# A fused patch-embedding, attention and expert kernel: three engines' period loops written out, and the settings at the start dealt out anew

## The chip, the cores and the metric

One core of a Trainium2 chip runs one launch. The metric is device time in microseconds (us); before the change it is 2317.34 us, the median of three runs (2316.63 to 2318.75). The engines are TensorE (PE in the profile; PEld its weight loads), VectorE (DVE), ScalarE (ACT), GpSimd (POOL) and SyncE (SP), which here only issues DMAs. Each engine runs a program of its own; semaphores order them.

## The reference

All of it is fp32, for 128 images of 224 x 224 and 128 texts of 77 tokens, width 192:

```
h   = concat(patches(x) @ W.T + b + pos,  txt)            # 196 + 77 = 273 tokens per image
n   = layernorm(h)[..., :96]
q   = cos(n) * cos(theta)                                 # 12 heads of 8
h   = h + softmax(q q^T / sqrt(8)) q @ W_combine.T
z   = layernorm(h) @ router_w + router_b                  # 4 experts
e   = argmax(z)
h   = h + (gelu(layernorm(h) @ w1[e] + b1[e]) @ w2[e] + b2[e])
```

## The kernel before

**Two stages.** The main stage handles images in pairs, one pair in a *period*: patches times W, layernorm, cosine, scores and softmax, values, W_combine, second layernorm, the choice of an expert, and a scatter of each token's row into a table sorted by expert. The tile stage then takes the table in tiles of 256 rows through the expert's two matrices and scatters the rows into the output.

**The main stage's order.** Each engine has a hand-written list of steps (`PE_ORDER`, `DVE_ORDER` and so on, L75 to L85) that it runs in every period; a step names an image relative to the period's pair, so that several pairs are under way at once. `do_period` runs a list once. TensorE runs all periods written out (`all_periods`, L154). VectorE, ScalarE, GpSimd and SyncE use `run_periods` (L161): the first periods (up to `LOOP_FROM`, 7) written out, then a hardware loop of 13 turns whose body has four periods, then the last ones written out. In the loop semaphore counts are worked out from the loop's register. The body of VectorE begins with `angle` (L721 to L734; L727 is its first instruction) and ends with `com0` (L787); that of ScalarE begins with exponentials (L610), that of SyncE with the moves of values (L431) and ends with the load of a piece of patches (L391).

**The router, folded.** The router's logits come out of the same matmuls as the embedding. `router_w` is centred by its own mean over the 192 features (a matmul with `ones_d`, L927, then a subtraction, `centred`, L653), and then W, pos and W_combine are multiplied by it (L933, L937, L940) to give four more columns of each; VectorE copies these behind the weights (L666 to L668). pos_T gets the bias b_T first (L650).

**The start.** SyncE issues eleven DMAs of constants in a row (L376 to L383), all on one semaphore. GpSimd makes 67 settings one after the other (L475 to L524), each waiting for the one before: small constants, large clears (`h`, `v` which lies in `w_sb`, `v_rest`, `qa_T`, `attn_T`, `o_T`, `rows`), token numbers in `rows` (L511 to L515), masks. TensorE waits for all 67 and for all eleven DMAs before its first matmul, SyncE waits for the 67 before it loads the first patches, ScalarE before cos(theta) (L588). VectorE adds the biases, subtracts the mean, bends theta into range, waits for the cosine, the settings and the folds, and copies. Then TensorE embeds the four patches that are left over of each image, for 32 images at a time (`make_corner`, L947), and the periods begin.

Of the kernel before, what the change touches and what calls it, by code (L numbers as in the profile page):

```python
# [9 lines left out]
ALU = mybir.AluOpType  # L10
# [5 lines left out]
D = 192  # L16
# [14 lines left out]
NQ, NH, DK = 96, 12, 8  # L31
# [10 lines left out]
NE = 4  # L42
# [9 lines left out]
TURN = 8  # L52
# [20 lines left out]
POOL_ORDER = ("rstd2:-4 rstd1:4 scatter:-4 scatter:-3").split()  # L73
# [27 lines left out]
LOOP_TURNS = (B // 2 - 4 - LOOP_FROM) // (TURN // 2)  # L101
# [32 lines left out]
class Tally:  # L134


    def __init__(self):
        self.count, self.per_loop, self.reg = 0, 0, None

    def now(self):  # L140
        return self.count if self.reg is None else self.reg * self.per_loop + self.count

    def add(self):
        self.count += 1
# [9 lines left out]
def all_periods(order, do):  # L154


    for p in range(FIRST, LAST + 1):
        do_period(p, None, order, do)


def run_periods(eng, order, do, links=None, per_period=0):  # L161


    for p in range(FIRST, LOOP_FROM):
        do_period(p, None, order, do)
    with eng.Fori(0, LOOP_TURNS) as j:
        if links:
            links.reg, links.per_loop, began = j, TURN // 2 * per_period, links.count
        for r in range(TURN // 2):
            do_period(LOOP_FROM + r, j, order, do)  # L170
    if links:
        assert links.count - began == links.per_loop, (links.count - began, links.per_loop)
        links.reg, links.count = None, began + LOOP_TURNS * links.per_loop
    for p in range(LOOP_FROM + TURN // 2 * LOOP_TURNS, LAST + 1):
        do_period(p, None, order, do)

# [57 lines left out]
def early_fusion_kernel(nc, pieces, corners, corner, txt, txt_T, w_patch, w_nat, b_patch, b_T, pos, pos_T, theta, w_combine,  # L234
                        w_com_nat, w_router, b_router, experts, sorted_rows, out):
    ctx = ExitStack()
    with ctx:
# [3 lines left out]
        def sem(name):  # L241
            return ctx.enter_context(nc.semaphore(name))


        w_patch_sb = sb("w_patch_sb", [128, KP, E4])
# [90 lines left out]
        pv_bank = ctx.enter_context(nc.psum_tensor("pv_bank", [128, 512], f32))  # L336
        job_banks = [ctx.enter_context(nc.psum_tensor(f"job_bank{n}", [128, 512], f32)) for n in range(3)]

        consts_loaded, consts_made, theta_cos, consts_ready = (
            sem("consts_loaded"), sem("consts_made"), sem("theta_cos"), sem("consts_ready"))  # L340
        x_loaded = [sem(f"x_loaded{s}") for s in range(X_SLOTS)]
# [24 lines left out]
            sem("ffn2_done"), sem("summed"), sem("out_ready"))  # L366
        dve_chain, pool_chain = sem("dve_chain"), sem("pool_chain")

        N_CONST_DMAS = 11
        N_MADE = 67  # L370

        block = ctx.enter_context(nc.Block())

        @block.sync
        def _(sp):
            for dst, src in ((w_router_sb[:], w_router), (w_nat_sb, w_nat), (w_com_nat_sb[:], w_com_nat),  # L376
                             (pos_T_sb[:], pos_T), (b_T_sb[:], b_T),
                             (w_patch_sb[:, :, 0:D], w_patch), (pos_sb[:, :, 0:D], pos),
                             (b_patch_sb[:], b_patch.partition_broadcast(128)),
                             (normed[:, 0, :], theta.partition_broadcast(128)),  # L380
                             (w_combine_sb[:, 0:D], w_combine),
                             (b_router_sb[:], b_router.partition_broadcast(128))):
                sp.dma_start(dst, src).then_inc(consts_loaded, 16)  # L383
# [19 lines left out]
            def store_corners(first, end):  # L403
                for c in range(first, end):
                    sp.wait_ge(corner_ready, c + 1)
                    sp.dma_start(corner[32 * c:32 * c + 32].rearrange("b r e -> (b r) e"),
                                 corner_rows[:, E4 * c:E4 * c + E4]).then_inc(corner_stored, 16)
                sp.wait_ge(corner_stored, 16 * end)

            def load_texts(img):  # L410
                if img.reg is None and img.base == 0:
                    store_corners(0, 1)
                if img.reg is None and img.base == 4 and CORNER_TILES > 1:
                    store_corners(1, CORNER_TILES)
                if img.back(4).exists:
                    sp.wait_ge(done["patchA"], img.pairs(1, -1))
                sp.dma_start(txt_T_sb[:, img.pair_two], txt_T[img.pairs(1)]).then_inc(txt_T_loaded[img.pair_two], 16)
                if img.back(H_SLOTS).exists:
                    sp.wait_ge(read[ADDED_LAST], img.n(1, 2 - H_SLOTS))
                for x in range(2):  # L420
                    s, b = img.h_slot + x, img.n(1, x)
                    sp.dma_start(h[TEXT_AT[x], s, 1, 0:D], txt[b, 0:HALF, :]).then_inc(txt_loaded[s], 16)
                    sp.dma_start(h[CORNER:REST, s, 2, 0:D], txt[b, HALF:TX, :]).then_inc(txt_loaded[s], 16)
                    sp.dma_start(h[0:CORNER, s, 2, :], corner[b]).then_inc(txt_loaded[s], 16)
# [13 lines left out]
                    sp.dma_start(h[TEXT_AT[x], s, 1, D:E4], txt_score[0:HALF, img.pair_two, x]).then_inc(txt_scored[s], 16)  # L438
                    sp.dma_start(h[CORNER:REST, s, 2, D:E4], txt_score[HALF:TX, img.pair_two, x]).then_inc(txt_scored[s], 16)

            sp.wait_ge(consts_made, N_MADE)
            do = {"loadA": load_a, "loadB": load_b, "texts": load_texts, "vrest": move_values, "tscore": move_scores}
            run_periods(sp, SP_ORDER, lambda step, img, p: do[step](img))

# [21 lines left out]
        @block.gpsimd  # L466
        def _(pool):
            made = [0]

            def make(ins):  # L470
                made[0] += 1
                ins.then_inc(consts_made, 1)
                pool.wait_ge(consts_made, made[0])
# [11 lines left out]
                make(pool.memset(order[:, :, 0:NT - 1, e], float(NE - e)))  # L485
                make(pool.memset(order[0:REST, :, NT - 1, e], float(NE - e)))
            make(pool.memset(onehot[:], 0.0))
            make(pool.memset(attn_T[:], 0.0))
            make(pool.memset(h[:], 0.0))
            make(pool.memset(v.rearrange("p s t h x -> p (s t h) x"), 0.0))  # L490
            make(pool.memset(v.rearrange("p s t h x -> p (s t h) x")[:, :, DK], 1.0))
            make(pool.memset(v_rest[:], 0.0))
            make(pool.memset(qa_T[:], 0.0))
            make(pool.memset(ones_d[:], 1.0 / D))
            make(pool.memset(o_T[:], 1.0))
            make(pool.memset(rows[:], 0.0))
            make(pool.memset(pad_rows[:], 0.0))
            make(pool.memset(hidden[96:97], 1.0))
            make(pool.iota(stride[:], [[0, 1]], base=SLOTS * T, channel_multiplier=0))
# [2 lines left out]
            for e in range(NE):  # L502
# [3 lines left out]
                           allow_small_or_imprecise_dtypes=True))  # L506
            make(pool.iota(tile_no[:], [[1, TILES]], base=0, channel_multiplier=0,
                           allow_small_or_imprecise_dtypes=True))
            for s in range(SLOTS):
                token = rows[:, s, :, TOK_AT].bitcast(i32)  # L510
                make(pool.iota(token[:, 0:1], [[0, 1]], base=s * T, channel_multiplier=1))  # L511
                make(pool.iota(token[PATCH_AT[s % 2], 1:2], [[0, 1]], base=s * T + 128, channel_multiplier=1))
                make(pool.iota(token[TEXT_AT[s % 2], 1:2], [[0, 1]], base=s * T + TI, channel_multiplier=1))
                make(pool.iota(token[0:REST, 2:3], [[0, 1]], base=s * T + TI + HALF - CORNER, channel_multiplier=1))
                make(pool.iota(token[0:CORNER, 2:3], [[0, 1]], base=s * T + 128 + HALF, channel_multiplier=1))  # L515
# [44 lines left out]
                                            rows[0:n, s, t, :], None).then_inc(scattered[s], 16)  # L560

            do = {"rstd1": rstd_1, "rstd2": rstd_2, "scatter": scatter}
            run_periods(pool, POOL_ORDER, lambda step, img, p: do[step](img), chain, 3)

            pool.dma_start(sorted_rows[NE * CAP:NE * CAP + TB, :].rearrange("(p j) r -> p j r", j=TJ),
                           pad_rows[:, None, :].to_broadcast([128, TJ, ROW])).then_inc(pads_stored, 16)
# [18 lines left out]
        def _(act):  # L585
# [37 lines left out]
                else:  # L623
                    read_pv(img)

            run_periods(act, ACT_ORDER, step_of)

            def gelu(tile):
                act.wait_ge(ffn1_done, tile.index(1))
# [8 lines left out]
        def _(dve):  # L638
            chain = Tally()

            def link(ins):
                chain.add()
                ins.then_inc(dve_chain, 1)
                dve.wait_ge(dve_chain, chain.now())

            dve.wait_ge(consts_loaded, 16 * N_CONST_DMAS)
            dve.tensor_tensor(pos_sb[:, :, 0:D], pos_sb[:, :, 0:D], b_patch_sb[:, None, :].to_broadcast([128, 3, D]),
                              ALU.add).then_inc(consts_ready, 1)
            for c in range(2):
                ins = dve.tensor_scalar(pos_T_sb[:, c], pos_T_sb[:, c], b_T_sb[:, c:c + 1], None, ALU.add)  # L650
            ins.then_inc(consts_ready, 1)
            dve.wait_ge(router_mean, 1)
            dve.tensor_tensor(centred[:], w_router_sb[:], pair_ps[0][0:96, 0:1, 0:NE].to_broadcast([96, 2, NE]),  # L653
                              ALU.subtract).then_inc(router_ready, 1)
            x, tmp, bent = normed[:, 0, :], turns_sb[:, 0, :], cos_x[:, 0, 0, :]
            link(dve.tensor_scalar(tmp, x, 1 / TWO_PI, ROUND, ALU.mult, ALU.add))
            link(dve.tensor_scalar(bent, tmp, ROUND, -6.28125, ALU.subtract, ALU.mult))
# [4 lines left out]
            dve.wait_ge(theta_cos, 2)  # L662
            dve.wait_ge(consts_ready, 2)
            dve.wait_ge(consts_made, N_MADE)
            dve.wait_ge(folded, 1)
            dve.tensor_copy(w_patch_sb[:, :, D:E4], pair_ps[0][:, 1, 0:KP * NE].rearrange("p (k e) -> p k e", e=NE))  # L666
            dve.tensor_copy(pos_sb[:, :, D:E4], pair_ps[1][:, 0, 0:3 * NE].rearrange("p (t e) -> p t e", e=NE))
# [194 lines left out]
                else:  # L862
                    place_rows(img)

            run_periods(dve, DVE_ORDER, step_of, chain, 23)

            dve.wait_ge(read["rank"], B // 2)
            for e in range(NE):
# [52 lines left out]

        @block.tensor
        def _(pe):
            pe.wait_ge(consts_made, N_MADE)
            pe.wait_ge(consts_loaded, 16 * N_CONST_DMAS)
            for c in range(2):
                ins = pe.matmul(pair_ps[0][0:96, 0, 0:NE], ones_d[:], w_router_sb[:, c], start=c == 0, stop=c == 1)  # L927
            ins.then_inc(router_mean, 1)
            pe.wait_ge(router_ready, 1)
            pe.wait_ge(consts_ready, 2)  # L930
            for k in range(KP):
                for c in range(2):
                    pe.matmul(pair_ps[0][:, 1, NE * k:NE * k + NE], w_nat_sb[:, c, 128 * k:128 * k + 128], centred[:, c],  # L933
# [6 lines left out]
                ins = pe.matmul(pair_ps[1][0:NQ, 1, 0:NE], w_com_nat_sb[:, c], centred[:, c], start=c == 0, stop=c == 1)  # L940
            ins.then_inc(folded, 1)
            pe.wait_ge(weights_ready, 1)

            def make_corner(c):
                pe.wait_ge(corner_loaded[c], 16)
# [251 lines left out]
```

## Time and profile before

| | |
|---|---|
| median of 3 runs | 2317.34 us |
| the profiled execution | 2314.62 us |
| its span in the profile | 2312.9 us |
| TensorE busy | 2176.1 us |
| VectorE busy | 1683.1 us |
| ScalarE busy | 1390.0 us |
| GpSimd busy | 1008.2 us |
| mean granted TensorE clock | 0.972 |

The span is what the profile sees of the program's instructions; the execution's own time is 1.7 us longer. In a row of the timeline the columns are the start, the duration, the engine, the line of the kernel, the operation, what is written and read, how many instructions are merged, and in brackets how long the engine was idle before it and what ended that; "issue" is time in which it waited for nothing that the profile shows. A q behind an engine's name is its sequencer.

### The profile page before, as it was taken

How to read it: one execution, taken by the hardware profiler on the slowest of the kernel's cores; microseconds unless marked ns; L12 is line 12 of the kernel's file. 1: busy time of each engine (PE TensorE's matmuls, PEld its weight loads, DVE VectorE, ACT ScalarE, POOL GpSimd, SP SyncE). 2: the span in 40 equal slices, each digit the busy share in tenths (PEclk: the TensorE clock that was granted, in tenths of full speed). 3: DMA queues.
4: the chain of work that ended last, by engine and by line, in shares of the span. 5: the costliest groups of instructions: out<-in, count | busy, mean ns of one | idle time of the engine just before them, and what ended most of it. 6: DMA issues, size and time to landing. Idle time of an engine off the chain costs nothing.

```text
span 2312.9 us, 66317 instructions
## 1 busy us (share of the span) xinstructions
PE 2176.1 (94%) x21772; PEld 1535.5 (66%) x21772; DVE 1683.1 (73%) x5803; ACT 1390.0 (60%) x2394; POOL 1008.2 (44%) x1456
## 2 busy tenths in 40 slices
PE   4899999999999999999999999999994699999997
PEld 4666666666666666666666666666652588888886
DVE  1588887877878787878778787878874466666664
ACT  0477777777777777777777777777773122222221
POOL 3023443334433343433343333433335466666665
PEclk9899999999999999999999999999997799999999
DMA  3222222222222222222222222223210577776674
GB/s 112 59 73 69 71 80 72 79 67 72 72 74 83 68 69 71 79 81 69 68 77 72 78 74 68 72 72 88 69 26 31 180 218 213 212 219 213 212 217 131
DMA packets 165681, 233.02 MB, mean 101 GB/s; under 512 B 70368, under 2 KB 115357, under 8 KB 165360
## 3 DMA queue, kind: packets, MB, share of 16 engines
q1 hardware_dynamic: 130992, 173.11, 26.1%
q0 software_dynamic: 34368, 55.99, 7.3%
q8 instruction: 157, 2.57, 0.5%
q14 instruction: 164, 1.34, 0.2%
HBM read 171.65 MB, written 56.91 MB: 99 GB/s over the span
## 4 chain that ended last, share of the span: by engine, by line
PE 67%; issue 15%; POOL 13%; DVE 3%; ACT 1%; POOLq 0%; SPq 0%; DMA 0%; DVEq 0%; ACTq 0%
PE job_bank L971 16%; PE pv_bank L1039 16%; PE pair_ps L1021 11%; POOL out L578 9%; PE job_bank L1063 7%; PE job_bank L996 5%; PE pv_bank L1033 3%; PE job_bank L1047 2%; PE pair_ps L1013 2%; PE job_bank L1056 2%; POOL gate L576 2%; PE job_bank L984 1%; POOL sorted_rows L559 1%; DVE normed L727 1%; ACT probs L610 0%
## 5 line engine op out<-in xcount | busy, mean ns | idle before, releaser
L610 ACT ACTIVATE probs<-pair_ps 128x546 f32<-128x546 f32 x1536 | 878.4, 625 | 322.2 <-PE pair_ps L1021 310.2
L971 PE MATMUL job_bank<-w_patch_sb,x_sb 128*128 128x196 f32 x2304 | 441.1, 343 | 10.3 <-DVE h L691 6.2
L559 POOL DMA_INDIRECT sorted_rows<-rows,place x384 | 394.2, 1027 | 104.5 <-issue 104.5
L1039 PE MATMUL pv_bank<-probs,w_sb 128*32 128x273 f32 x6144 | 434.5, 400 | 0.2 <-ACT probs L610 0.2
L971 PEld LDWEIGHTS job_bank<-w_patch_sb,x_sb 128*128 128x128 f32 x2304 | 392.3, 197 | 24.7 <-issue 18.4
L631 ACT ACTIVATE hidden<-pair_ps,w_sb 96x256 f32<-96x256 f32 x280 | 116.4, 465 | 424.8 <-PE pair_ps L1123 424.8
L1021 PE MATMUL pair_ps<-qb_T,qa_T 32*128 32x273 f16 x3072 | 333.6, 283 | 24.7 <-ACT probs_rest L610 18.7
L578 POOL DMA_INDIRECT out<-o_sb,in_sb x280 | 279.1, 997 | 110.8 <-issue 110.8
L1021 PEld LDWEIGHTS pair_ps<-qb_T,qa_T 32*128 32x128 f16 x3072 | 109.5, 91 | 274.7 <-ACT probs L610 93.9
L1039 PEld LDWEIGHTS pv_bank<-probs,w_sb 128*32 128x32 f32 x6144 | 174.7, 110 | 144.0 <-issue 17.2
L1123 PE MATMUL pair_ps<-turned,w_sb 96*96 96x256 f32 x1120 | 266.4, 381 | 0.0
L537 POOL TENSOR_TENSOR rstd<-moments,eps 128x6 f32<-128x6 f32 x64 | 12.7, 199 | 548.6 <-DVE moments L709 548.6
L1123 PEld LDWEIGHTS pair_ps<-turned,w_sb 96*96 96x96 f32 x1120 | 176.0, 164 | 45.2
L1136 PE MATMUL job_bank<-w_sb,hidden 96*128 96x192 f32 (+1 forms) x1120 | 205.6, 325 | 0.0
L556 POOL TENSOR_TENSOR gate<-zero 1x1 f32<-1x1 f32 x128 | 27.7, 216 | 396.8 <-DVE place L830 391.9
L1136 PEld LDWEIGHTS job_bank<-w_sb,hidden 96*128 96x128 f32 (+1 forms) x1120 | 190.5, 190 | 10.9
L918 DVE TENSOR_TENSOR o_sb<-job_bank,o_sb 128x384 f32<-128x384 f32 x140 | 78.1, 558 | 160.2 <-PE job_bank L1136 160.2
L610 ACT ACTIVATE probs_rest<-pair_ps 96x546 f32<-96x546 f32 x256 | 145.2, 618 | 62.5 <-PE pair_ps L1013 37.3
L1063 PE MATMUL job_bank<-w_combine_sb,attn_T 96*128 96x196 f32 x768 | 180.8, 358 | 2.1 <-DVE attn_T L776 1.7
L727 DVE TENSOR_SCALAR normed<-h,moments,rstd 128x96 f32<-128x96 f32 x384 | 106.7, 334 | 55.1 <-issue 52.0
L1063 PEld LDWEIGHTS job_bank<-w_combine_sb,attn_T 96*128 96x128 f32 x768 | 122.3, 191 | 33.2 <-issue 15.6
L705 DVE BATCH_NORM_STATS2 stats<-h 128x6 f32<-128x192 f32 x384 | 111.8, 346 | 10.2 <-issue 9.2
(153 smaller groups left out, 3099.7 us busy)
## 6 DMA issues: line engine op xcount, KB each, us to landing
x_sb<-pieces SPq DMA_DIRECT2D x192, 384.0 KB, 3.5
w_sb<-experts SPq DMA_DIRECT2D x140, 336.9 KB, 3.4
in_sb<-sorted_rows SPq DMA_DIRECT2D x140, 200.0 KB, 2.5
txt_T_sb<-txt_T SPq DMA_DIRECT2D x64, 115.5 KB, 2.1
h<-txt SPq DMA_DIRECT2D x128, 48.0 KB
v_rest<-w_sb SPq DMA_DIRECT2D x384, 2.1 KB
sorted_rows<-rows,place POOLq DMA_INDIRECT x384
out<-o_sb,in_sb POOLq DMA_INDIRECT x280
```

The lines of the kernel that those rows point to most:

```text
L559: pool.indirect_dma_start(sorted_rows, bass.IndirectOffsetOnAxis(place[0:n, s, t:t + 1], 0), rows[0:n, s, t, :], None).then_inc(scattered[ ...
L578: pool.indirect_dma_start(out, bass.IndirectOffsetOnAxis(in_sb[:, k, j, TOK_AT:TOK_AT + 1].bitcast(i32), 0), o_sb[:, k, j, :], None, bound ...
L610: act.activation(out_, src, ACT.Exp, scale=DK ** -0.5).then_inc(exp_done, 1)
L631: ins = act.activation(hidden[0:96, tile.half, m, :], pair_ps[1][0:96, tile.half, m * TB:(m + 1) * TB], ACT.Gelu, bias=w_sb[0:96, tile.slo ...
L727: ins = dve.tensor_scalar(normed[:, t, :].rearrange("p (j c d) -> p c j d", j=NG, d=DK), h[:, img.h_slot, t, 0:NQ].rearrange("p (c j d) -> ...
L971: ins = pe.matmul(bank[:, at:at + E4], x_sb[:, q % X_SLOTS, k], w_patch_sb[:, k, :], start=k == 0, stop=k == KP - 1)
L996: ins = pe.transpose(dst[:, j * TP2 + 128 * t:j * TP2 + 128 * t + n], src, ident16[0:n, 0:n])
L1021: ins = pe.matmul(dst[:, x, 0:T], qa_T[at, two, j, 128 * c:128 * c + 128], qb_T[at, two, j, 0:T], start=True, stop=True)
L1039: ins = pe.matmul(pv_bank[32 * c:32 * c + 32, 0:T], values[:, at:at + 32], probs[:, half, c, t, :], start=False, stop=j == NG - 1 and t == 1)
L1063: ins = pe.matmul(bank[:, 256 * x:256 * x + E4], attn_T[:, 128 * t:128 * t + 128], w_combine_sb[:], start=True, stop=True)
L1123: ins = pe.matmul(pair_ps[1][0:96, tile.half, m * TB:(m + 1) * TB], w_sb[0:96, k, c * D + 96 * m:c * D + 96 * m + 96], turned[:, tile.half ...
L1136: ins = pe.matmul(job_banks[tile.half][:, TB * j:TB * j + D], hidden[0:rows_m, tile.half, m, 128 * j:128 * j + 128], w_sb[0:rows_m, k, (2 ...
```

## The change

VectorE, ScalarE and GpSimd run all periods written out; SyncE keeps `run_periods`, which loses what it needed for the other three. At the start the router's weights get a semaphore of their own, and so do the four loads that the fold needs, which move up in SyncE's row. GpSimd makes `ones_d` first and no longer clears the large buffers: VectorE clears them (`h` before the router's mean is subtracted, the others behind the addition to pos_T). GpSimd waits for these clears before it writes token numbers, and SyncE waits for the first of them before it loads texts, no longer for the settings at the beginning. TensorE takes the mean and the folds as soon as their own operands are there, and waits for the settings behind the folds.

```diff
-def run_periods(eng, order, do, links=None, per_period=0):
+def run_periods(eng, order, do):
     for p in range(FIRST, LOOP_FROM):
         do_period(p, None, order, do)
     with eng.Fori(0, LOOP_TURNS) as j:
...
         def _(sp):
-            for dst, src in ((w_router_sb[:], w_router), (w_nat_sb, w_nat), (w_com_nat_sb[:], w_com_nat),
-                             (pos_T_sb[:], pos_T), (b_T_sb[:], b_T),
-                             (w_patch_sb[:, :, 0:D], w_patch), (pos_sb[:, :, 0:D], pos),
+            sp.dma_start(w_router_sb[:], w_router).then_inc(router_loaded, 16)
+            for dst, src in ((b_T_sb[:], b_T), (pos_T_sb[:], pos_T), (w_nat_sb, w_nat), (w_com_nat_sb[:], w_com_nat)):
+                sp.dma_start(dst, src).then_inc(folds_loaded, 16)
+            for dst, src in ((w_patch_sb[:, :, 0:D], w_patch), (pos_sb[:, :, 0:D], pos),
...
             def load_texts(img):
                 if img.reg is None and img.base == 0:
+                    sp.wait_ge(cleared, 1)
                     store_corners(0, 1)
...
-            sp.wait_ge(consts_made, N_MADE)
...
         def _(pool):
             made = [0]
+            pool.memset(ones_d[:], 1.0 / D).then_inc(ones_made, 1)
...
-            make(pool.memset(attn_T[:], 0.0))
-            make(pool.memset(h[:], 0.0))
-            make(pool.memset(v.rearrange("p s t h x -> p (s t h) x"), 0.0))
-            make(pool.memset(v.rearrange("p s t h x -> p (s t h) x")[:, :, DK], 1.0))
-            make(pool.memset(v_rest[:], 0.0))
-            make(pool.memset(qa_T[:], 0.0))
-            make(pool.memset(ones_d[:], 1.0 / D))
-            make(pool.memset(o_T[:], 1.0))
-            make(pool.memset(rows[:], 0.0))
...
+            pool.wait_ge(cleared, N_CLEARED)
             for s in range(SLOTS):
                 token = rows[:, s, :, TOK_AT].bitcast(i32)
...
-            run_periods(pool, POOL_ORDER, lambda step, img, p: do[step](img), chain, 3)
+            all_periods(POOL_ORDER, lambda step, img, p: do[step](img))
...
-            run_periods(act, ACT_ORDER, step_of)
+            all_periods(ACT_ORDER, step_of)
...
         def _(dve):
...
+            dve.memset(h[:], 0.0).then_inc(cleared, 1)
+            dve.wait_ge(router_mean, 1)
+            dve.wait_ge(router_loaded, 16)
+            dve.tensor_tensor(centred[:], w_router_sb[:], pair_ps[0][0:96, 0:1, 0:NE].to_broadcast([96, 2, NE]),
+                              ALU.subtract).then_inc(router_ready, 1)
+            dve.wait_ge(folds_loaded, 16 * 4)
+            for c in range(2):
+                ins = dve.tensor_scalar(pos_T_sb[:, c], pos_T_sb[:, c], b_T_sb[:, c:c + 1], None, ALU.add)
+            ins.then_inc(consts_ready, 1)
+            dve.memset(rows[:], 0.0).then_inc(cleared, 1)
+            dve.memset(v_rest[:], 0.0).then_inc(cleared, 1)
+            values = v.rearrange("p s t h x -> p (s t h) x")
+            dve.memset(values, 0.0).then_inc(cleared, 1)
+            dve.wait_ge(cleared, 4)
+            dve.memset(values[:, :, DK:DK + 1], 1.0).then_inc(cleared, 1)
+            dve.memset(qa_T[:], 0.0).then_inc(cleared, 1)
+            dve.memset(attn_T[:], 0.0).then_inc(cleared, 1)
+            dve.memset(o_T[:], 1.0).then_inc(cleared, 1)
             dve.wait_ge(consts_loaded, 16 * N_CONST_DMAS)
             dve.tensor_tensor(pos_sb[:, :, 0:D], pos_sb[:, :, 0:D], b_patch_sb[:, None, :].to_broadcast([128, 3, D]),
                               ALU.add).then_inc(consts_ready, 1)
...
             dve.wait_ge(consts_made, N_MADE)
+            dve.wait_ge(cleared, N_CLEARED)
             dve.wait_ge(folded, 1)
...
-            run_periods(dve, DVE_ORDER, step_of, chain, 23)
+            all_periods(DVE_ORDER, step_of)
...
         def _(pe):
-            pe.wait_ge(consts_made, N_MADE)
-            pe.wait_ge(consts_loaded, 16 * N_CONST_DMAS)
+            pe.wait_ge(ones_made, 1)
+            pe.wait_ge(router_loaded, 16)
...
             pe.wait_ge(router_ready, 1)
-            pe.wait_ge(consts_ready, 2)
+            pe.wait_ge(folds_loaded, 16 * 4)
+            pe.wait_ge(consts_ready, 1)
...
             pe.wait_ge(weights_ready, 1)
+            pe.wait_ge(consts_made, N_MADE)
```

## Rows read from the trace of the kernel before

**Rows 1.** The page: busy time, share of the span and instructions.

```profile
PE 2176.1 (94%) x21772; PEld 1535.5 (66%) x21772; DVE 1683.1 (73%) x5803; ACT 1390.0 (60%) x2394; POOL 1008.2 (44%) x1456
```

**Rows 2.** Windows, busy us: stretch, length, engines, TensorE's clock, DMA share, GB/s.

```profile
119.00:245.00 126.00, 125.86 (x1452) 82.08 (x1452) 101.56 (x380) 98.79 (x164) 44.45 (x61) 1.00 0.25 72
...
363.50:371.50 8.00, 6.35 (x54) 4.89 (x46) 3.43 (x14) 5.05 (x8) 4.74 (x8) 0.79 0.29 72
```

**Rows 3.** Timeline of VectorE, the copy of the text scores, once a period.

```profile
219.19 0.15 DVE L689 COPY txt_score<-job_bank 77x8 f32<-77x8 f32 x1
244.66 0.15 DVE L689 COPY txt_score<-job_bank 77x8 f32<-77x8 f32 x1
...
346.60 0.15 DVE L689 COPY txt_score<-job_bank 77x8 f32<-77x8 f32 x1
376.08 0.15 DVE L689 COPY txt_score<-job_bank 77x8 f32<-77x8 f32 x1
...
1588.77 0.15 DVE L689 COPY txt_score<-job_bank 77x8 f32<-77x8 f32 x1
1614.23 0.15 DVE L689 COPY txt_score<-job_bank 77x8 f32<-77x8 f32 x1
```

**Rows 4.** Timeline at a jump of VectorE and ScalarE; VectorE's waits over the run.

```profile
366.27 0.38 DVE L727 TENSOR_SCALAR normed<-h,moments,rstd 128x96 f32<-128x96 f32 x1 [2.62 <-issue]
...
364.87 1.14 ACT L610 ACTIVATE probs_rest<-pair_ps 96x546 f32<-96x546 f32 x2 [2.00 <-PE pv_bank L1039]
...
DVE normed L727 <- issue: 52.0, 24, 2.7
```

**Rows 5.** Timeline of SyncE's issues on both sides of its jump.

```profile
344.40 0.36 SPq L391 DMA_DIRECT2D x_sb<-pieces  x1
345.33 2.26 SPq L431 DMA_DIRECT2D v_rest<-w_sb  x3
```

**Rows 6.** Timeline of TensorE's fold and the first corner.

```profile
28.73 5.28 PE L933 MATMUL pair_ps<-centred,probs 96*128 96x4 f32 x24 [0.25 <-DVE centred L653]
...
36.44 0.78 PE L940 MATMUL pair_ps<-centred,w_com_nat_sb 96*96 96x4 f32 x4
...
37.73 4.29 PE L947 MATMUL pair_ps<-w_patch_sb,in_sb 128*128 128x196 f32 x12 [0.51 <-DVE w_combine_sb L668]
```

**Rows 7.** SyncE's fifth issue, and issues with KB and us to landing.

```profile
2.66 0.43 SPq L383 DMA_DIRECT2D b_T_sb<-b_T  x1
...
b_T_sb<-b_T SPq DMA_DIRECT2D x1, 0.8 KB, 5.1
```

**Rows 8.** VectorE's memsets and two tensor_scalars: mean ns, or min/median/max.

```profile
L707 DVE MEMSET spare<- 1x1 f32 x1 | 0.1, 59 | 0.0
...
L880 DVE MEMSET tile_expert<- x1: 175/175/175, 1785.0 to 1785.0; 1x140 f32 x1
...
L656 DVE TENSOR_SCALAR turns_sb<-normed 128x96 f32<-128x96 f32 x1 | 0.2, 199 | 0.0
...
L732 DVE TENSOR_SCALAR turns_sb<-normed x128: 309/310/622, 65.9 to 1708.6; 128x288 f32<-128x288 f32 x128
```

**Rows 9.** Timeline of GpSimd's settings.

```profile
4.33 4.02 POOL L489 MEMSET h<- 128x4704 f32 x1
...
18.36 0.26 POOL L497 MEMSET pad_rows<- 128x200 f32 x1
...
21.78 0.14 POOL L511 IOTA rows<- 128x1 int32 x1
...
27.16 0.46 POOL L524 MEMSET v_rest<- 17x16 f32 x3
```

**Rows 10.** Timeline of the start: ScalarE's table and cosine, VectorE's first instruction.

```profile
30.25 1.28 ACT L588 ACT_TABLE_LOAD   x1 [30.25 <-DVE cos_x L661]
31.54 0.37 ACT L588 ACTIVATE cos_theta<-cos_x,half_pi 128x96 f32<-128x96 f32 x1
...
11.30 0.76 DVE L647 TENSOR_TENSOR pos_sb<-pos_sb,b_patch_sb 128x576 f32<-128x576 f32 x1 [11.30 <-DMA b_router_sb<-b_router]
```

More of the change, by code:

```diff
@@ L137, in __init__ @@
     def __init__(self):
-        self.count, self.per_loop, self.reg = 0, 0, None
+        self.count = 0
     def now(self):
-        return self.count if self.reg is None else self.reg * self.per_loop + self.count
+        return self.count
     def add(self):
@@ L166, in run_periods @@
     with eng.Fori(0, LOOP_TURNS) as j:
-        if links:
-            links.reg, links.per_loop, began = j, TURN // 2 * per_period, links.count
         for r in range(TURN // 2):
             do_period(LOOP_FROM + r, j, order, do)
-    if links:
-        assert links.count - began == links.per_loop, (links.count - began, links.per_loop)
-        links.reg, links.count = None, began + LOOP_TURNS * links.per_loop
     for p in range(LOOP_FROM + TURN // 2 * LOOP_TURNS, LAST + 1):
@@ L337, in early_fusion_kernel @@
         job_banks = [ctx.enter_context(nc.psum_tensor(f"job_bank{n}", [128, 512], f32)) for n in range(3)]
+        router_loaded, folds_loaded, ones_made, cleared = (
+            sem("router_loaded"), sem("folds_loaded"), sem("ones_made"), sem("cleared"))
         consts_loaded, consts_made, theta_cos, consts_ready = (
@@ L367, in early_fusion_kernel @@
         dve_chain, pool_chain = sem("dve_chain"), sem("pool_chain")
-        N_CONST_DMAS = 11
-        N_MADE = 67
+        N_CONST_DMAS = 6
+        N_MADE = 58
+        N_CLEARED = 8
         block = ctx.enter_context(nc.Block())
@@ L648, in _ @@
                               ALU.add).then_inc(consts_ready, 1)
[L649 to L654, printed above, removed]
             x, tmp, bent = normed[:, 0, :], turns_sb[:, 0, :], cos_x[:, 0, 0, :]
```

## The prediction

> **What bounds the kernel now.** The page comes first: TensorE is busy for 94% of the span, no other engine for over 73% [rows 1]. So I ask where TensorE is not full, and which of these places the change touches.
>
> The windows of busy time answer in part. Between 119 and 245 us TensorE is busy for 125.86 of 126 us at clock 1.00. There the period loop has not begun, and every engine's program is written out already. In 363.5 to 371.5 us, inside the loop, it is busy for 6.35 of 8 us, and its clock is 0.79 [rows 2].
>
> To place that, I took one instruction that runs once in a period, VectorE's copy of the text scores (L689), as a period mark [rows 3]. Written-out periods are 25.47 us long, before the loop (219.19 to 244.66) and behind it (1588.77 to 1614.23). In the loop three periods of a turn are like them, and the fourth is long: 346.60 to 376.08 is 29.48 us. From 219.19 to 1588.77 there are 52 periods in 1369.58 us; at 25.47 they would take 1324.4. **45.1 us are lost**, in 12 long periods (a loop of 13 turns jumps back 12 times), some 3.75 us in each.
>
> What stops a long period? The timeline of the engines at 363 to 367 us and the waits summed. VectorE stands for 2.62 us before L727, the first instruction of the loop's body; the releaser is "issue", no semaphore. Over the run this comes to 52.0 us in 24 stops, two for each jump. ScalarE stands for 2.00 us before its first exponentials of the body [rows 4]; the profile puts that down to a matmul, but it is again the first instruction behind a jump. TensorE then waits for both, and its clock falls from 1.00 to 0.79, between its levels of 1.2 and 2.4 GHz [rows 2]: a gap and a slow spell behind it.
>
> **Part 1: the written-out programs.** They remove 12 jumps on VectorE, ScalarE and GpSimd. TensorE has no spare time in which it would catch up afterwards, as it is full in the written-out periods; by the same token nothing else holds such a period above 25.47. I therefore take the whole 45.1 us. What is late next: SyncE keeps its loop. Its jump lies between L391 (344.40 + 0.36) and L431 (345.33), so it costs 0.6 us at most [rows 5]. I cost it at nothing: by the code it loads pieces into four slots, of which a period reads three, so a piece lies ready; if that cover went, 0.6 x 12 = 7 us would come back. GpSimd is busy for 44% [rows 1], and its jump goes too. The register arithmetic that the loop needed ran on the sequencers beside other work: nothing.
>
> **Part 2: the start.** All that TensorE does waits for GpSimd's last setting, at 27.16 + 0.46 = 27.6 us [rows 9]. Then come the router's mean, 24 + 12 + 4 fold matmuls from 28.73 to 37.2, VectorE's three copies, and the first corner at 37.73 [rows 6]. Everything behind hangs on that corner, so what counts is how much earlier it starts. Three chains could set it.
>
> *TensorE's fold.* VectorE begins at about 0.8 us (an estimate: SyncE's fifth issue starts at 2.66 and each takes some 0.47 [rows 7], so the engines start there) and clears h first; the router's weights, first in the queue, are there by then, and centred follows. The four fold loads take the places up to the fifth, the last starts at 2.66 and lands 5.1 us later: 7.8 [rows 7]. The two additions to pos_T behind that have 768 elements together, an estimate of 1.0 us from L647's 0.76 for 576 [rows 10]: 8.8. The folds take 37.2 - 28.73 = 8.5 us: 17.3. This is no longer the last.
>
> *VectorE's clears.* Behind its wait for the fold loads stand seven clears, and GpSimd waits for all of them; if a load is late by x, all that follows is late by x. They have 2400 + 512 + 4608 + 144 + 1728 + 384 + 768 = 10,544 elements per partition; h has 4704. The trace has two VectorE memsets, 59 ns for 1 element and 175 ns for 140: 0.83 ns per element by the difference, 1.25 with the start spread over the elements. As a lower bound stand two tensor_scalars, 199 ns for 96 elements and 310 for 288: 0.58 [rows 8]. I take 1.04, the middle of the two memset figures, since both come from this very operation: h ends at 0.8 + 4.9 = 5.7, and the seven take 11.0 + 7 x 0.05 = 11.3, so 8.8 + 11.3 = 20.1 us.
>
> By the rows' difference alone, 0.83, the seven would end at 17.9. The Trainium skill ("VectorE: DVE Perf Modes", section "Zero memsets can be issued as uint32 (trn2)") says that a memset takes one cycle per element whatever the type; with the 0.96 GHz of the same page that is an estimate of 1.04 ns. That speaks against the move, for GpSimd clears h at 0.85 ns (4.02 us [rows 9]): by the rule each clear becomes dearer, and only the overlap gains; the sum is then as it stands, against 2.2 us more by the rows' difference.
>
> *GpSimd.* It sheds the stretch from 4.33 to 18.36, 14 us, and comes to its new wait at about 7.8 instead of 21.78; there it idles until 20.1. Behind the wait stands what ran from 21.78 to 27.6, 5.8 us [rows 9]: 26.0 with the hand-over. TensorE, VectorE and ScalarE all need that. Then ScalarE loads its table and takes the cosine, 30.25 to 31.91 now, 1.7 us [rows 10], and VectorE copies, at most the 0.5 between the last fold and the corner [rows 6]: **the first corner starts at 28.2 instead of 37.73, 9.5 us earlier.** The cosine used to hide beside the folds; it no longer does. By the other prices of a clear the start is at 23.3 (0.58), 26.0 (0.83) or 30.5 (1.25): a gain of 7.2 to 14.4.
>
> SyncE's wait for the settings goes too, so the first pieces set out some 20 us earlier. Worth nothing: TensorE reads them only behind the corner (37.73 + 4.29 now [rows 6]). They follow the constants in the same queue; these had landed by 11.30 [rows 10] and are needed at 20.1, so 9 us cover any delay that the pieces cause, and beyond them each us would cost one. SyncE's new wait for h (5.7) stands before the text loads, which wait for the corner anyway. From the corner on the same steps follow in the same order, so I carry the 9.5 through. The tile stage is untouched.
>
> **Sum.** 45.1 + 9.5 = 54.6 us. The profiled execution took 2314.6 us (span 2312.9): 2260.0. The median of the runs is 2.7 above it, so 2317.3 - 54.6 = **2262.7**.
>
> **The rivals.**
> - *The start gives nothing (chance 0.09).* A clear far dearer than 1.25 ns would undo the overlap: needed are 9.5 / 10,544 = 0.9 ns more per element than I take. Against it stand both memset rows [rows 8]. The time would be 2317.3 - 45.1 = 2272.2.
> - *Cheap clears (0.12).* At 0.58 ns the gain at the start is 14.4: 2257.8. For it: other VectorE work with one input reaches this. Against it: the 140 elements took 175 ns [rows 8].
> - *Written-out code stops too (0.04), the other side.* The stop at a jump is an engine that has nothing to issue. If the longer written-out programs had such a stop in each period, 52 x 3.75 = 195 us would stand against 54.6: 2457.7. It decides from 54.6 / 52 = 1.05 us per period on. Against it: before and behind the loop all three engines' programs are written out, and the period is 25.47 with TensorE full [rows 2, 3].
> - *The jump only moves to SyncE (0.03).* Its loop stays. Were its jump to hold up the pieces for as long as VectorE's holds up TensorE now, all 45.1 would stay lost: 2307.9. Against it: 0.6 us at its jump [rows 5].
>
> **How the numbers follow.** The forecast has the other 0.72. The range must hold 8 in 10: it goes from the cheap clears with 2 us for the spread between runs, 2256, to the rival without a gain at the start, 2273. Outside are the last two rivals and some of the tails. About 0.2%, 4.6 us, is what a measurement of this kernel can tell from no change; of the cases only the third rival lies above it on the slow side: faster 0.94, same 0.02 (should the fourth take the 9.5 as well), slower 0.04.
>
> **What would show it.** Period marks 25.47 apart from one end to the other, no long fourth period, no "issue" before the counterpart of L727, TensorE at clock 1.00 throughout. In the start: a memset of h of about 4.9 us on VectorE, GpSimd idle until about 20, the first corner at about 28.2. I am wrong if the marks keep a mean over 26 us, or if the corner starts after 31 or before 23 us.

## The result, and the profile after

| | before | after |
|---|---|---|
| median of 4 runs | 2317.80 us (2316.63 to 2318.75) | 2255.87 us (2255.58 to 2256.45) |
| the profiled execution | 2314.62 us | 2255.59 us |
| its span | 2312.9 us | 2253.8 us |

The ratio is 0.9733, 95% interval 0.9717 to 0.9750: faster by 61.9 us, where 54.6 were forecast. The measured median lies 0.13 us below the range's low end. The two profiled executions are 59.0 us apart; it is these that the following splits up.

The page of the changed kernel, busy time and a queue of instruction packets (packets, MB, share of 16 DMA engines):

```profile
PE 2152.9 (96%) x21772; PEld 1516.3 (67%) x21772; DVE 1691.4 (75%) x5811; ACT 1391.5 (62%) x2394; POOL 1009.1 (45%) x1448
...
q14 instruction: 88, 0.72, 0.1%
```

The same queue on the page of the kernel before:

```profile
q14 instruction: 164, 1.34, 0.2%
```

TensorE's program keeps its written-out periods, and the other queue of instruction packets moves 157 in both kernels; so I read this one as fetching code for the engines whose loops went. Written out, the longer programs fetch less code, not more. The period marks (L694 now, the counterpart of [rows 3]):

```profile
205.87 0.15 DVE L694 COPY txt_score<-job_bank 77x8 f32<-77x8 f32 x1
231.34 0.15 DVE L694 COPY txt_score<-job_bank 77x8 f32<-77x8 f32 x1
...
333.20 0.15 DVE L694 COPY txt_score<-job_bank 77x8 f32<-77x8 f32 x1
358.67 0.15 DVE L694 COPY txt_score<-job_bank 77x8 f32<-77x8 f32 x1
...
1530.13 0.15 DVE L694 COPY txt_score<-job_bank 77x8 f32<-77x8 f32 x1
1555.60 0.15 DVE L694 COPY txt_score<-job_bank 77x8 f32<-77x8 f32 x1
```

From the fourth mark on every period is 25.47 us. The 52 periods that took 1369.58 us take 1324.26: 45.3 us. The windows show what TensorE makes of that, against [rows 2]: full, at clock 1.00, also at the end of the stretch.

```profile
119.00:245.00 126.00, 125.91 (x1459) 82.29 (x1455) 102.68 (x388) 98.38 (x163) 44.61 (x62) 1.00 0.25 73
...
1500.00:1626.00 126.00, 125.92 (x1469) 81.58 (x1468) 104.22 (x390) 98.20 (x165) 53.11 (x75) 1.00 0.27 76
```

The start, from the timeline of all engines (answers to [rows 6, 9, 10]):

```profile
1.84 3.98 DVE L638 MEMSET h<- 128x4704 f32 x1 [1.84 <-issue]
...
8.49 5.25 PE L939 MATMUL pair_ps<-centred,probs 96*128 96x4 f32 x24 [5.18 <-DVE pos_T_sb L645]
...
16.16 0.78 PE L946 MATMUL pair_ps<-centred,w_com_nat_sb 96*96 96x4 f32 x4
...
16.67 0.78 DVE L653 MEMSET qa_T<- 128x864 uint32 x1
...
17.96 0.70 DVE L655 MEMSET o_T<- 128x768 f32 x1
...
18.80 0.14 POOL L503 IOTA rows<- 128x1 int32 x1 [11.44 <-DVE o_T L655]
...
20.83 1.28 ACT L580 ACT_TABLE_LOAD   x1 [20.83 <-DVE cos_x L665]
...
24.24 0.46 POOL L516 MEMSET v_rest<- 17x16 f32 x3
24.73 0.37 ACT L580 ACTIVATE cos_theta<-cos_x,half_pi 128x96 f32<-128x96 f32 x1 [2.62 <-POOL v_rest L516]
...
25.52 3.74 PE L954 MATMUL pair_ps<-w_patch_sb,in_sb 128*128 128x196 f32 x12 [8.58 <-DVE w_combine_sb L673]
```

Read the brackets: the corner waits 8.58 us behind a finished fold; the copies before it wait for the cosine, the cosine 2.62 us for GpSimd's last setting, GpSimd 11.44 us for VectorE's last clear. The chain of the forecast is there, but shorter: the corner starts at 25.52, 12.2 us earlier instead of 9.5. The ramp (from the corner to mark 3, counting the 64 marks from 0) and the tail (from the last mark to the end) give 1.5 us more: corner to first mark 9.58 to 9.23, marks 0 to 3 70.02 to 69.26, tail 622.24 to 621.84. 12.2 + 1.5 + 45.3 = 59.0.

### The profile page after: what moved, and what is told of

Its sections match the earlier page's. It is cut to its first block, busy times and chain, and to the rows that moved or that the text cites. A ratio compares the mean times of both kernels' runs of the same rounds, so it can differ in the third digit from the quotient of the medians.

```text
span 2253.8 us, 62677 instructions
## 1 busy us (share of the span) xinstructions
PE 2152.9 (96%) x21772; PEld 1516.3 (67%) x21772; DVE 1691.4 (75%) x5811; ACT 1391.5 (62%) x2394; POOL 1009.1 (45%) x1448
## 4 chain that ended last, share of the span: by engine, by line
PE 72%; issue 12%; POOL 12%; DVE 1%; ACT 1%; DMA 0%; POOLq 0%; SPq 0%; DVEq 0%
PE job_bank L978 18%; PE pv_bank L1046 17%; PE pair_ps L1028 12%; POOL out L570 9%; PE job_bank L1070 7%; PE job_bank L1003 6%; PE pv_bank L1040 3%; PE pair_ps L1020 3%; PE job_bank L1054 2%; PE job_bank L1063 2%; POOL gate L568 1%; PE job_bank L991 1%; POOL sorted_rows L551 1%; PE pair_ps L954 0%; ACT probs L602 0%
## 5 line engine op out<-in xcount | busy, mean ns | idle before, releaser
L551 POOL DMA_INDIRECT sorted_rows<-rows,place x384 | 404.9, 1054 | 125.7 <-issue 125.7
L978 PE MATMUL job_bank<-w_patch_sb,x_sb 128*128 128x196 f32 x2304 | 430.4, 337 | 9.9 <-DVE h L696 6.2
L978 PEld LDWEIGHTS job_bank<-w_patch_sb,x_sb 128*128 128x128 f32 x2304 | 381.6, 192 | 24.3 <-issue 18.0
L1028 PE MATMUL pair_ps<-qb_T,qa_T 32*128 32x273 f16 x3072 | 326.1, 282 | 6.6 <-ACT probs L602 5.4
L775 DVE RECIPROCAL recip<-job_bank 128x36 f32<-128x36 f32 x128 | 48.6, 379 | 99.4 <-PE job_bank L1054 99.4
L792 DVE TENSOR_TENSOR rows<-job_bank,h 128x392 f32<-128x392 f32 x128 | 72.1, 563 | 65.5 <-PE job_bank L1070 65.5
```

Source lines behind the costliest of these rows:

```text
L551: pool.indirect_dma_start(sorted_rows, bass.IndirectOffsetOnAxis(place[0:n, s, t:t + 1], 0), rows[0:n, s, t, :], None).then_inc(scattered[ ...
L978: ins = pe.matmul(bank[:, at:at + E4], x_sb[:, q % X_SLOTS, k], w_patch_sb[:, k, :], start=k == 0, stop=k == KP - 1)
L1028: ins = pe.matmul(dst[:, x, 0:T], qa_T[at, two, j, 128 * c:128 * c + 128], qb_T[at, two, j, 0:T], start=True, stop=True)
```

## The experiments

**The two parts by themselves.** First the changed start with the loops put back:

```diff
-            all_periods(DVE_ORDER, step_of)
+            run_periods(dve, DVE_ORDER, step_of, chain, 23)
```

and so for ScalarE and GpSimd.

> The start of the changed kernel, with the period loops of VectorE, ScalarE and GpSimd put back. Theory: the two parts of the change simply add up. Between the two profiled executions the first corner moved 12.2 us, the ramp behind it and the tail gave another 1.6, and the stretch with the loop 45.3; the median moved 2.9 more than that sum, and I put this down to the loops (their stops last a little longer in most runs than in the one profiled). Then this kernel takes 2317.8 - 13.8 = 2304.0, with the first corner at 25.5 and 12 long periods of 29.2 to 29.5 us. Rival 1: the 2.9 us belong to the start; then 2301.1. Rival 2: the parts depend on each other (the loop's stops fall on something else once the start has moved); then the time is off both by over 3 us.

Measured: 2293.59 us (kernel before beside it 2315.17 over 15 runs; ratio 0.9914, 0.9901 to 0.9928): 21.6 us less, not 13.8. The corner starts at 25.6, so 8 us come from elsewhere: the stretch of 52 periods takes 1362.0 us instead of 1369.58, though its code is the same. Rival 2 holds. VectorE's waits summed show a difference:

```profile
DVE normed L737 <- issue: 43.0, 12, 3.8
```

12 stops, one for each jump, of 3.5 us or so, where [rows 4] has 24, two for each jump, and 52.0 us in all.

Then the old start with all three engines written out (the reverse edits on the kernel before):

> The start of the kernel before, with all periods of VectorE, ScalarE and GpSimd written out. Theory (the parts add up, and the 2.9 us belong to the loops): 2317.8 - 45.3 - 2.9 = 2269.6, all period marks 25.47 apart, first corner at 37.7. Rival 1 (the 2.9 us belong to the start): 2272.5. Rival 2 (the parts depend on each other): off both by over 3 us.

Measured: 2269.23 us (ratio 0.9803, 0.9789 to 0.9816), 45.9 us less than the 2315.17; all marks 25.47 apart. So 21.6 and 45.9, in sum 67.5, give 59.3 together: 8 us are gained twice if one adds: either part shortens the same stops. The 2.9 us did not belong to either: see below.

**Where the body lies in the code.** What differs for the loop between the two starts? VectorE's program is ten instructions longer ahead of its body, counted in the trace. The next two kernels change that on the kernel before, the first by ten:

```diff
+            for i in range(10):
+                dve.memset(pushed[:, i:i + 1], 0.0)
             dve.wait_ge(consts_loaded, 16 * N_CONST_DMAS)
```

> The kernel before, with ten one-element memsets more at the very start of VectorE's program (where VectorE waits for the constants until 11.3 us anyway), so that everything behind them lies ten instructions further on in its code. Start and loops are as before. Theory: what a jump back costs VectorE hangs on where the loop's body begins in its code. In the kernel before the body begins two instructions ahead of a piece of code that must be fetched too, so VectorE stops twice (2.4 and 1.8 us); with the changed start, whose program is ten instructions longer ahead of the body, it stops once (3.5 us), and the loop stretch is 7.6 us shorter. Then this kernel shows one stop of 3.5 us at each jump and takes 7 to 8 us less than the kernel before. Rival: the shorter stops with the changed start come from its timing; then two stops as before, and no difference over 1.5 us.

> The same with 64 memsets, some 4 us of VectorE's wait for the constants. Theory (the place of the body in the code): again one stop for each jump, not two, and shorter than 3.5 us if the whole stop there was two fetches in a row; 7 to 15 us less than the kernel before. Rival (timing): two stops, no difference over 1.5 us.

Measured against 2317.39 us: ten do-nothing memsets 2308.44 (ratio 0.9961, 0.9949 to 0.9974), 64 of them **2297.87** (0.9917, 0.9897 to 0.9937), 9.0 and 19.5 us less, where 7 to 8 and 7 to 15 were foretold. First the timeline and the waits of the one with ten, then of that with 64:

```profile
367.53 0.84 DVE L730 TENSOR_SCALAR normed<-h,moments,rstd 128x96 f32<-128x96 f32 x3 [3.42 <-issue]
...
DVE normed L730 <- issue: 42.1, 12, 3.8
```

```profile
366.75 0.81 DVE L730 TENSOR_SCALAR normed<-h,moments,rstd 128x96 f32<-128x96 f32 x3 [2.42 <-issue]
...
DVE normed L730 <- issue: 29.5, 12, 2.8
```

52.0, 42.1, 29.5 us of stops for the same loop, by its place in the code. The rival (timing) is out: the first corner stays at 37.73 and 37.79 us. Both kernels also have one new small tile, `pushed`; as it is the same in both, it cannot be what parts 42.1 from 29.5. With 64 memsets 8 of the 12 long periods take 27.1 to 27.6 us, about as long as with ScalarE's loop alone (below): VectorE's shorter stop then hardly counts.

**Which engine's loop costs what.** The changed kernel with one loop put back each time, by the edit above for that engine alone. ScalarE:

> The changed kernel with ScalarE's loop alone put back (a body of 298 instructions, four periods). Theory: each engine's stop counts by itself, and ScalarE's is the first that TensorE meets: a stop of 2.0 to 2.4 us in each of 12 jumps, a gap of some 1.3 us on TensorE and 3.4 us at half clock behind it, which cost 1.7 more: 12 x 3.0 = 36 us, 2292, with long periods of 28.4. Rival: VectorE's stop is what makes a period long and ScalarE's lies in its shadow; ScalarE idles 5.5 us in a period and makes its stop good: within 6 us of the changed kernel, 2256 to 2262.

Measured: 2281.89 us (0.9864, 0.9849 to 0.9879), 26 more than the changed kernel: the rival is out, the size overstated. The marks tell why: of 12 long periods 4 take 28.7 to 28.9 us and 8 take 27.0 to 27.2. The gap on TensorE comes every time (first line, timeline); the slow spell behind it does not (windows, one long period of either sort: the clock stands behind the five engines). In the trace four of the 12 jumps have such a spell, and they are the four long ones.

```profile
457.42 0.29 PE L1033 MATMUL pair_ps<-qb_T,qa_T 32*128 32x273 f16 x2 [1.33 <-ACT probs_rest L607]
```

```profile
350.00:362.00 12.00, 10.54 (x88) 8.32 (x80) 6.87 (x24) 8.22 (x13) 6.85 (x9) 0.86 0.29 79
760.00:775.00 15.00, 13.58 (x187) 7.99 (x187) 12.37 (x52) 10.69 (x21) 6.75 (x11) 1.00 0.11 30
```

VectorE:

> The changed kernel with VectorE's loop alone put back (a body of 507 instructions). Theory: VectorE is late by its two stops, 4.5 us, and idles only 4.4 us in a period, so the cosine, and with it the exponentials behind it, come late: TensorE waits some 1 to 2 us and falls to half clock for 3.4 us: 12 x 3 = 36 us, 2292. As both loops together cost 45, each alone must then cost less than its sum. Rival: ScalarE's stop alone makes a period long, VectorE makes its own good before TensorE needs anything: within 6 us of the changed kernel, 2256 to 2262.

Measured: **2311.18 us** (0.9979, 0.9969 to 0.9988), 55 more than the changed kernel and 18 more than with all three loops on the same start (2293.59). Neither theory foresaw this. VectorE stops once, for 3.38 us here, and TensorE, which nothing has slowed down before, has to wait 2.76 us for VectorE's copy of qa_T:

```profile
458.26 0.82 DVE L737 TENSOR_SCALAR normed<-h,moments,rstd 128x96 f32<-128x96 f32 x3 [3.38 <-issue]
...
461.84 0.90 PE L1059 MATMUL job_bank<-ident,o_T 128*128 128x128 f32 x3 [2.76 <-DVE qa_T L774]
```

The stops come to 42.7 us in all, less than the 55 lost. The one long period whose clock stays at 1.00 takes 28.45 us, the other eleven, with a slow spell, 29.8 to 31.5. With ScalarE and GpSimd in loops too (the changed start with all loops), TensorE has a gap earlier, behind ScalarE's stop:

```profile
457.62 0.29 PE L1033 MATMUL pair_ps<-qb_T,qa_T 32*128 32x273 f16 x2 [1.42 <-ACT probs_rest L607]
```

There TensorE's step behind the copy of qa_T does not wait. VectorE stops for as long as here, so I take it that it catches up while TensorE stands. The stops of two engines overlap; with this start, taking away ScalarE's loop (and GpSimd's, which costs nothing, as follows) makes the kernel slower. GpSimd:

> The changed kernel with GpSimd's loop alone put back (99 instructions, 12 jumps). Theory: its jump takes 0.2 us beside waits of about 6 us in a period: 2255.9, no difference above 1 us. Rival: its register work lies ahead of the reciprocal root that VectorE waits for, so each period grows by some 0.1 us: 2255.9 + 52 x 0.1 = 2261.

Measured: 2255.76 us, as the changed kernel. GpSimd's loop alone costs nothing.

**The jump or the length of the body.** ScalarE in a loop, but with half the body:

```diff
-            all_periods(ACT_ORDER, step_of)
+            run_short(act, ACT_ORDER, step_of, TURN // 2, 2 * LOOP_TURNS)
```

(`run_short` is `run_periods` with two periods in a turn, and counts worked out for it.)

> The changed kernel with ScalarE in a loop again, but with a body of two periods (some 149 instructions) and 26 turns, so 25 jumps back instead of 12. Theory: a stop comes where a loop's body is longer than the code that an engine holds, so that a jump back has to fetch its target again; SyncE's body of 180 instructions jumps in 0.3 us, ScalarE's of 298 in 2.7. Then these 25 jumps take 0.3 us each, hidden in ScalarE's idle time, and the time is that of the changed kernel, 2255.9 within 2 us. Rival: a jump costs ScalarE 2 us or more as such, whatever the body; then the loss is about twice that of ScalarE's loop with the long body.

Measured: 2258.54 us (2254.79 to 2261.41), 2.7 above the changed kernel, just over what was foretold, against 26 with half as many jumps of the long body. Of the 2.7, 1.9 lie in the 52 periods (1326.13 for 1324.26), as one period of each turn takes 25.54 instead of 25.47; what makes it so was not tried. The timeline of ScalarE at one of the 25 jumps (just ahead of the exponentials at 299.57) and the window of the 52 periods, in which TensorE is full:

```profile
299.57 1.13 ACT L614 ACTIVATE probs_rest<-pair_ps 96x546 f32<-96x546 f32 x2 [0.26 <-PE pair_ps L1032]
...
206.56:1532.69 1326.13, 1326.10 (x15342) 866.44 (x15340) 1093.47 (x4109) 1034.91 (x1717) 554.05 (x780) 1.00 0.26 75
```

No stop, only the usual 0.26 us for a matmul. So a jump as such is cheap, and the stop came with the long bodies: those of 99, 150 and 180 instructions (GpSimd, ScalarE, SyncE) jumped without one, those of 298 and 507 (ScalarE, VectorE) did not. Each short body was tried at hardly more than one place in the code, so whether one would stop elsewhere is open.

What does a stop wait for? The pages count the packets of the code queue, here with ScalarE's long loop, with VectorE's loop and with ScalarE's short loop:

```profile
q14 instruction: 133, 1.09, 0.2%
...
q14 instruction: 125, 1.02, 0.2%
...
q14 instruction: 73, 0.59, 0.1%
```

All written out it is 88. So the long bodies are fetched again at their jumps, and the short one is not. The kept traces also time each packet. With VectorE's loop alone two of them start in each of the 12 stops, and in 11 of these VectorE goes on 1.85 to 1.92 us after the second has ended; with ScalarE's long loop alone each stop begins with one, and ScalarE goes on 1.25 to 1.45 us after its end. That the stop is a fetch of code is thereby shown. With 64 memsets ahead VectorE goes on 1.5 to 1.8 us after the first packet already, which is why its stop is shorter; by what rule the place decides how many fetches it waits for is not shown.

**The spread of the kernel before.**

> The kernel before once more, for another profile of it. The profiled execution was 2.7 us below the median of its runs, those of the changed kernel are not. Theory: the stops at the 12 jumps differ from run to run; in the first profile 3 long periods were 29.48 to 29.54 us and 9 were 29.24, and a run of 2317 has nearly all of them at 29.5 or over. Rival: the difference lies outside the loop, at the start or in the tile stage, and the long periods are as before.

Measured: 2317.23 us, 2311.68 to 2323.38 over ten runs; this profile has a span of 2317.0 us, 4.1 above the first. Of these 2.2 lie behind the last mark (this kernel's window, then that of the first profile), 1.4 in the 52 periods, 0.5 in the ramp:

```profile
1692.50:2317.00 624.50, 556.71 (x3532) 462.56 (x3530) 379.24 (x935) 165.99 (x366) 365.62 (x490) 0.94 0.56 172
```

```profile
1690.63:2312.90 622.27, 555.23 (x3532) 462.37 (x3530) 379.04 (x935) 165.92 (x366) 365.58 (x490) 0.94 0.57 173
```

The theory's sign did not come: of the 12 long periods 8 take 29.23 to 29.25 us as before, 3 take 29.48, and one takes 30.92, which accounts for the 1.4. The rival holds in the main: it is spread, more of it outside the loop.

This profile shows one thing more. Three windows, behind the first, the second and the last jump:

```profile
363.00:375.00 12.00, 8.70 (x88) 6.22 (x87) 6.99 (x22) 7.46 (x12) 7.02 (x9) 1.00 0.31 86
472.00:480.00 8.00, 7.70 (x51) 6.90 (x51) 5.35 (x18) 5.89 (x9) 4.29 (x5) 0.79 0.33 90
1530.00:1542.00 12.00, 10.11 (x78) 7.73 (x77) 8.44 (x27) 6.65 (x10) 2.81 (x4) 0.86 0.38 109
```

TensorE has no slow spell behind the first jump and one behind the second, and both periods take the same, 29.23 and 29.24 us. In the two profiles 13 of 14 spells begin before VectorE's second stop has ended, and their periods are no longer than those without one. The fourteenth, behind the last jump, begins 3.7 us after the second stop, and its period is the one of 30.92. So in the kernel before the spell mostly hides behind VectorE's stops.

> The changed kernel unaltered, beside the two above on one chip, for its own spread and for a comparison with the kernel before over more runs. The kernel before had medians of 2315.2 and 2315.9 over 15 runs each here, against 2317.8 over its first four. Theory: the changed kernel stays at 2255.9 within 1 us, so the gain over the kernel before is near 59.5, as the two profiles have it (59.0), and the 2.9 us that the first medians showed beyond them were the spread of the kernel before. Rival: it keeps near 61.9.

Measured: 2256.70 us (2249.61 to 2259.01) beside 2317.39 for the kernel before: 60.7, between the two. The three series have the kernel before at 2315.17, 2315.88 and 2317.39; a gain of 59 to 62 is what can be said. The second profile of the changed kernel also repeats the two main parts (corner at 25.30, 52 periods in 1324.26) but not the gain in the ramp: corner to first mark 9.75, marks 0 to 3 70.06, as in the kernel before. So 1.1 of the 1.5 us above are spread.

**A version faster than both.** The changed kernel's start still has the fold done at 16.9 us and the corner at 25.5. The order of the clears is the cause, so:

```diff
-            pool.wait_ge(cleared, N_CLEARED)
+            pool.wait_ge(cleared, 3)
...
+            values = v.rearrange("p s t h x -> p (s t h) x")
+            dve.memset(values, 0.0).then_inc(cleared, 1)
             add_corner(0)
+            dve.wait_ge(cleared, 4)
+            dve.memset(values[:, :, DK:DK + 1], 1.0).then_inc(cleared, 1)
+            dve.memset(qa_T[:], 0.0).then_inc(cleared, 1)
+            dve.memset(attn_T[:], 0.0).then_inc(cleared, 1)
+            dve.memset(o_T[:], 1.0).then_inc(cleared, 1)
+            dve.wait_ge(cleared, N_CLEARED)
```

with these clears gone from their old place, and GpSimd's masks ahead of its wait.

> The changed kernel with GpSimd's masks ahead of its wait, that wait only for h, rows and v_rest, and VectorE's clears of v, qa_T, attn_T and o_T behind the folded weights, beside the first corner. Theory: in the changed kernel the first corner (25.5) hangs on VectorE's clears (18.7), then GpSimd's 5.9 us of settings, then the cosine; the fold itself is done at 16.9. Then the corner starts at about 17.4, 8.1 us earlier, and as the late clears fit into VectorE's idle time (3.9 us beside the corner, 2.1 in the 4.7 behind it) all of it is kept: 2255.9 - 8 = 2247.8. Rival: the ramp is bound by something of its own (the pieces' loads, the texts), which then comes later relative to the corner: less than 3 us gained, 2253 or more.

Measured: **2248.46 us** (2243.97 to 2250.23), 0.9701 of the kernel before (0.9687 to 0.9715), 7.4 below the changed one in its first runs, 8.2 below in its later ones. The timeline of the start:

```profile
16.24 0.37 ACT L580 ACTIVATE cos_theta<-cos_x,half_pi 128x96 f32<-128x96 f32 x1 [1.18 <-POOL v_rest L516]
...
17.67 4.29 PE L954 MATMUL pair_ps<-w_patch_sb,in_sb 128*128 128x196 f32 x12 [0.52 <-DVE w_combine_sb L665]
18.64 3.90 DVE L674 MEMSET w_sb<- 128x4608 f32 x1 [1.03 <-issue]
...
22.46 0.30 DVE L670 TENSOR_TENSOR o_sb<-pair_ps,pos_sb 128x196 f32<-128x196 f32 x1
```

Now the corner follows the fold with 0.52 us between. It starts 7.9 us earlier (25.52 to 17.67). 0.5 of them go again, as the late clear of v ends at 22.5 and the addition to the corner, which could have come at 22.0, stands behind it.

## Why the prediction was wrong

- **The loops, 45.1 us: right** (45.3). The reasoning from written-out periods to the whole stretch held, and SyncE's loop cost nothing. What the prediction did not know is that 45.1 is the price of this loop at this place in the code; the shift of ten instructions alone is worth 9 us. It also named TensorE's slow spell as part of a long period; in the kernel before 13 of 14 spells did not make their period longer (29.24 with one, 29.23 without).
- **The start, 9.5 us: the step that failed; it was 12.2.** Two terms were too large. In "VectorE's clears" I took 1.04 ns per element, between two figures from small memsets; the large ones take 0.85 (3.98 us for h's 4704), near the small ones' difference, 0.83, and qa_T's 1728 halves went as 864 words. The seven clears were busy for 8.5 us instead of 11.0; 1.8 us of gaps ahead of and between them, where I had 0.35, gave part of it back, and the additions ahead of them ended 0.5 us earlier than I had it, at 8.34. So the clears ended at 18.66 instead of 20.1. The Trainium skill ("VectorE: DVE Perf Modes", section "Zero memsets can be issued as uint32 (trn2)") counts one cycle per element; with the 0.96 GHz of the same page an estimate for h is 4.9 us. The measurement decides, 3.98. So the move did not make h dearer, 4.02 before [rows 9].
- The second of the two terms: in "Then ScalarE loads its table and takes the cosine", 1.7 us stood behind GpSimd. The load ran from 20.83, as soon as theta was bent, while the cosine still waited for the settings; only 0.37 stood behind. [rows 10] had it already behind VectorE's cos_x, but there the settings were done at 27.6, before both, so the row could not tell the two apart. From GpSimd's end to the corner it took 0.8 us, not 2.2. These two make the 2.7 us.
- **"The tile stage is untouched", "I carry the 9.5 through"**: this held within the spread. In the first profile the ramp and the tail gave 1.5 us more, in pieces under 0.8. In the second profile of the changed kernel the ramp's 1.1 is gone, and the first corner takes 4.29 us as before, not 3.74; the tail's 0.4 lies within the 2.2 by which two profiles of the kernel before differ there.
- **The step from the profile to the median.** I took 54.6 from 2317.3, but the sum was made on an execution of 2314.6. The 2.7 between them are spread of the kernel before; by its second profile most of it lies outside what the change touches. The changed kernel's first median lies only 0.3 above its profiled execution, so the difference of medians came out 2.9 above that of the profiles. Over the later runs it is 60.7, not 61.9.
- **The sum of the miss:** 2.7 at the start, 0.2 in the loops, 1.5 in the ramp and the tail and 2.9 from profile to median make the 7.3 by which 61.9 exceeds 54.6.
- **The range** let only the clears pull down. Its low end had 2 us for all else, and the ramp and the spread together took 4.4. It is 2257.8 - 2 = 2255.8 rounded up, so the 0.13 us below it say little; the later median, 2256.70, lies above it. What was wrong is the size of the gain at the start.
- The rivals: written-out code does not stop, the jump does not move to SyncE, the start did give something. The cheap clears were nearest, at a price of 0.85, not 0.58. (If the jump had moved to SyncE, the time would be 2262.7 + 45.1 = 2307.8; the prediction has 2307.9.)

## What to carry to other kernels

Where an engine stands with no semaphore behind it at the first instruction of a hardware loop's body, and again a fixed number of periods later, count the body's instructions: here bodies of 298 and 507 paid at each jump, bodies of 99 to 180 and written-out code did not, and the price changed when a few instructions were put ahead of the body. So time a change to the start of a program against its loops too, for here ten instructions that do nothing were worth 9 us and 64 of them 19.5. Stops of several engines hide one another, so one loop taken away alone may make things worse; and in a chain of settings ask of each link whether it is needed now, as the clears that came last here were needed last.

## What had not been expected

The stops of VectorE at a jump took 4.3, 3.5 or 2.5 us by the place of the body in the code (52.0, 42.1, 29.5 us over 12 jumps). TensorE's slow spell (clock 0.86 over 12 us, 1.00 in another window with the same gap) followed only some of equal gaps, 4 of 12 with ScalarE's loop, and such a period was 1.7 us longer than the others; in the kernel before that held for 1 of 14 spells. VectorE's memset of 4704 fp32 elements takes 3.98 us, GpSimd's 4.02.
